# VectorE's order in the last head pairs of a multi-query attention kernel, with one projection, one key norm and two filler matmuls moved or dropped

### What does this kernel compute?

```python
xn = _layernorm(x, g_norm)                       # x: (4, 1024, 256)
q = xn @ Wq                                      # 16 heads of 128
k, v = split(xn @ Wkv)                           # one head of 128, shared
q, k = 4 * _l2norm(q * 16), 4 * _l2norm(k)
attn = softmax(einsum('bhid,bjd->bhij', q, k))
out = merge_heads(einsum('bhij,bjd->bhid', attn, v)) @ Wout
x = _layernorm(x + _layernorm(out, g_out))
gate, up = silu((x @ w_gate) * s_gate), (x @ w_up) * s_up
x = _layernorm(x + ((gate * up) @ w_down) * s_down)
```

### What does the change do?

At the start the key norm goes ahead of the last split of x on VectorE, and the two filler matmuls (AT_KEYS) ahead of the first scores are dropped. In the tail VectorE's operations are reordered: the query norm of the last pair goes behind the first p split, the sums and the fold of head 12 go later, three adds, reciprocals and folds change places, and the split of the last output weights goes behind a reciprocal. On PE the last output projection goes from behind the second gate chunk to behind the first. Apart from the two filler matmuls no operation is added or taken away.

```diff
             q_norm(0, 1)
+            k_norm(0, ps_out)
             x_split(3)
-            k_norm(0, ps_out)
             kt_split(0, ps_s[1][:, 0:OWN])
...
             p_split(n + 2)
-            sum_unit(2 * k, 2)
+            q_norm(k + 1)
             den_inverse(2 * k - 1)
             p_split(n + 3)
+            sum_unit(2 * k, 2)
+            y_add(2 * k - 1)
             sum_unit(2 * k, 3)
-            sum_fold(2 * k)
-            y_add(2 * k - 1)
-            q_norm(k + 1)
             p_split(LAST)
             for hd in range(2):
                 qt_split(k + 1, hd, ps_aux[:, hd * OWN:(hd + 1) * OWN])
+            sum_fold(2 * k)
             p_split(LAST + 1)
...
             sum_half(WHOLE + 1)
-            fold_half(WHOLE + 1)
-            wo_split(k + 1)
             out_split(WHOLE)
             y_add(2 * k)
+            fold_half(WHOLE + 1)
             p_split(LAST + 4)
             den_inverse(WHOLE)
+            wo_split(k + 1)
             p_split(LAST + 5)
...
             out_split(WHOLE + 2)
+            den_inverse(WHOLE + 2)
             y_add(WHOLE + 1)
-            den_inverse(WHOLE + 2)
             y_add(WHOLE + 2)
...
             sum_half(WHOLE + 4)
+            fold_half(WHOLE + 4)
             rows_norm(0)
-            fold_half(WHOLE + 4)
             y_add(WHOLE + 3)
...
             kv_project(1, ps_aux, range(PT, HT))
-            warm_up(AT_KEYS, ps_s[0][:, OWN:W], warm)
             scores(0)
...
                 if u == 0:
                     denominators(ITEMS - 1)
-                if u == 1:
                     project(ITEMS - 1)
```

More of the change, by code:

```diff
@@ L172, in bass_mqa_postln_swiglu_core @@
         CONSTS, F_DMAS, F_CASTS = 6, 6, 6
-        AT_START, AT_X, AT_KEYS = 11, (2, 4), 2
+        AT_START, AT_X = 11, (2, 4)
         def item_of(n):
```

### Where does the old version spend its time?

One profiled execution on the slowest core, in us unless ns is written; L12 is line 12 of the kernel. 1 busy time (PEld: TensorE's weight loads), 2 busy tenths in 40 slices (PEclk: granted clock), 3 DMA queues, 4 the chain that ended last, 5 costly groups with the idle time before them and its releaser, 6 DMA issues.

```text
span 299.9 us, 4537 instructions; the slowest of 8 cores (298.8 to 299.9 us)
## 1 busy us (share of the span) xinstructions
PE 283.6 (95%) x1699; PEld 247.1 (82%) x1699; DVE 267.0 (89%) x425; ACT 189.8 (63%) x250; POOL 32.6 (11%) x57
## 2 busy tenths in 40 slices
PE   6979999999999999999999999999989899999991
PEld 4878878887888788878887888788879798899891
DVE  3887799989997999799979997999798988889795
ACT  2467969595969596959675957594748553524560
POOL 2371200020002000200020002000200000302022
PEclk9999999999999999999999999999999999999997
DMA  5930200100020001000100010000000000000011
GB/s 149 266 76 3 65 8 1 50 22 0 0 63 9 0 3 48 22 2 0 51 20 2 0 35 2 1 0 2 1 0 2 0 2 0 3 1 0 2 35 35
DMA packets 10021, 7.37 MB, mean 25 GB/s; under 512 B 3856, under 2 KB 9488, under 8 KB 10000
## 3 DMA queue, kind: packets, MB, share of 16 engines
q1 hardware_dynamic: 9728, 7.09, 8.4%
q10 hardware_dynamic: 272, 0.00, 0.1%
HBM read 6.56 MB, written 0.52 MB: 24 GB/s over the span
## 4 chain that ended last, share of the span: by engine, by line
PE 58%; DVE 23%; issue 8%; ACT 6%; POOL 1%; DMA 1%; POOLq 0%; DVEq 0%; ACTq 0%
PE ps_out L998 18%; PE ps_s L974 15%; PE ps_aux L948 7%; DVE sum_a L583 5%; DVE acc_y L615 5%; PE ps_aux L1017 4%; PE ps_s L1096 3%; DVE p_lo L572 3%; ACT p_hi L404 2%; PE ps_aux L955 2%; ACT p L403 2%; PE ps_aux L1006 2%; DVE den L602 1%; DMA x_own<-in_L_attn_x_dram 1%; PE ps_aux L1107 1%
## 5 line engine op out<-in xcount | busy, mean ns | idle before, releaser
L403 ACT ACTIVATE p<-ps_s 128x1024 f32<-128x1024 f32 x60 | 61.8, 1030 | 44.8 <-PE ps_s L974 44.7
L572 DVE TENSOR_TENSOR p_lo<-p,p_hi 128x1024 fp32r<-128x1024 f32 x60 | 73.1, 1218 | 12.3 <-ACT p_hi L404 12.3
L404 ACT ACTIVATE p_hi<-ps_s 128x1024 fp32r<-128x1024 f32 x60 | 61.7, 1028 | 0.0
L974 PE MATMUL ps_s<-qT_lo,kT_hi 128*128 128x512 f32 (+1 forms) x152 | 54.6, 359 | 0.0
L974 PE MATMUL ps_s<-qT_hi,kT_lo 128*128 128x512 f32 (+1 forms) x152 | 54.4, 358 | 0.0
L974 PE MATMUL ps_s<-qT_hi,kT_hi 128*128 128x512 f32 (+1 forms) x152 | 54.3, 357 | 0.0
L998 PE MATMUL ps_out<-p_hi,v_lo 128*128 128x512 f32 (+1 forms) x136 | 51.9, 382 | 0.0
L998 PE MATMUL ps_out<-p_lo,v_hi 128*128 128x512 f32 (+1 forms) x136 | 50.1, 369 | 0.0
L998 PE MATMUL ps_out<-p_hi,v_hi 128*128 128x512 f32 (+1 forms) x136 | 50.0, 367 | 0.0
L974 PEld LDWEIGHTS ps_s<-qT_lo,kT_hi 128*128 128x128 f32 x152 | 28.7, 189 | 4.6
L974 PEld LDWEIGHTS ps_s<-qT_hi,kT_lo 128*128 128x128 f32 x152 | 28.7, 189 | 4.4
(11 more groups left out here) (165 smaller groups left out, 562.5 us busy)
## 6 DMA issues: line engine op xcount, KB each, us to landing
wq_raw<-in_L_attn_Wq_dram SPq DMA_DIRECT2D x8, 256.0 KB, 4.2
wo_raw<-in_L_attn_Wout_dram SPq DMA_DIRECT2D x8, 256.0 KB, 3.4
x_own<-in_L_attn_x_dram SPq DMA_DIRECT2D x2, 256.0 KB, 4.2
x_other<-in_L_attn_x_dram SPq DMA_DIRECT2D x2, 256.0 KB, 3.7
out_dram<-y SPq DMA_DIRECT2D x4, 128.0 KB, 1.7
wkv_raw<-in_L_attn_Wkv_dram SPq DMA_DIRECT2D x1, 256.0 KB, 4.8
wi_gate<-in_L_ffn_w_gate_dram SPq DMA_DIRECT2D x1, 256.0 KB, 5.1
wi_up<-in_L_ffn_w_up_dram SPq DMA_DIRECT2D x1, 256.0 KB, 5.5
```

The costliest lines, as they stand in the source:

```text
L403: act.activation(p32[n % NB][:, :], ps_s[n % 2][:, :], ACT.Exp, scale=SCALE)
L404: act.activation(p_hi[n % NB][:, :], ps_s[n % 2][:, :], ACT.Exp, scale=SCALE).then_inc(p_done, 1)
L572: nc.vector.tensor_tensor(p_lo[n % NB][:, :], p32[n % NB][:, :], p_hi[n % NB][:, :], ALU.subtract).then_inc(p_lo_done, 1)
L974: ins = pe.matmul(ps_s[n % 2][:, j * (W // per):(j + 1) * (W // per)], kT[a][:, (j0 + j) * P:(j0 + j + 1) * P], qT[k % 2][w][:, hd, q], st ...
```

### How long did it take before?

| what | before |
|---|---|
| device time, median of 3 | 302.48 us (302.33 to 302.8) |
| the profiled execution's own time | 301.83 us |
| its span, slowest core | 299.9 us |
| spans of the 8 cores | 298.8 to 299.9 us |
| PE busy | 283.6 us (95%) |
| DVE busy | 267.0 us (89%) |
| ACT busy | 189.8 us (63%) |

### What was predicted before the run?

PE was taken to set the end, standing still only where VectorE's in-order list comes late. Gains of 2.4 (tail stops), 0.2 (last projection) and 0.7 us (key norm) sum to 3.3 us, giving 299.2 us, range 298.2 to 300.9 us.

### What happened to the run time?

Faster: a run takes 1.4% less time than it did.

The changed kernel takes 298.65 us (median of five executions), before 302.48 us. The ratio to the kernel before is 0.9863, with a 95% interval of 0.9848 to 0.9879, which is 3.7 to 4.6 us less. Ratios in the experiments are to the kernel before as it ran beside each of them, so they differ a little from a quotient with 302.48 us. The profiled execution's longest span went from 299.9 to 295.9 us.

What follows compares the result with a forecast made beforehand.

Steps and rivals of the forecast that it cites:

- The two stops: PE's tail waits of 1.2 us before the last query transposes and 1.4 us before item 13's denominators, both predicted gained.
- the term of 2.4 us: Tail: predicted cap on the gains from the last query norm and the add of head 12 together, about 2.4 us.
- the first gain: Tail, last query transposes: they no longer wait for the query norm moved ahead, 1.2 us gained.
- The two terms of the cap: VectorE's tail list: it moves up by the 1.2 us query-norm gain alone, until its 1.23 us wait for ACT.
- The swap of reciprocal and add before item 15: Before the projection of item 15: PE's 0.7 us stop stays, since PE waits for both.
- The earlier last projection: Tail: the rows' norm starts sooner but the next gate chunk is pushed back; 0.2 us of the last wait gained.
- The key norm: Start: PE stood 1.58 us for it behind a split of 0.87 us; moving it up saves about 0.7 us.
- The dropped filler matmuls: Start: dropping them gives nothing, because PE then waits at the second key transposes, which stood 0.36 us already.
- The way to a slower result: Ahead of first scores: clock falls to 1.2 GHz, some 6.5 us takes twice as long, about 305.7 us; slower at 0.04.

### Why was the prediction right?

The forecast of 299.2 us was 0.55 us above the measured 298.65 us, and the gain came by the forecast ways: 3.3 us were forecast, and 3.83 us are found in PE's list from the first query transposes to the end. The main cause of the outcome: PE no longer stands in the tail for VectorE's last query norm (1.2 us) and for the add of head 12 (1.4 us), because VectorE does them before work that nobody waits for yet. (Items 13 to 18 are the halves of the last three heads.) These two moves alone, made in the kernel before, shortened PE's list from the second key transposes to the denominators of item 16 by 2.85 us, and the whole change shortened it there by 2.87 of its 3.83 us.

**The two stops: right in mechanism, too small in size.** The step that was off is the term of 2.4 us, a cap got from the first gain of 1.2 us and VectorE's wait of 1.23 us for ACT. The runs showed 2.87 us. Two things were left out.

First, a stop costs PE more than the idle time that the profile lists for it. With the query norm put back alone, PE stood 1.19 us and lost 1.40; with the add put back alone it stood 1.33 us and lost 1.50. Most of the difference is no pause of the engine but the way its records lie: in a run, these matmuls start 0.12 us apart while each record is 0.28 us long, and a stop is listed from the end of the last record. With the query norm put back the transposes start 1.48 us after the last score matmul:

```profile
220.95 0.28 PE L974 MATMUL ps_s<-qT_hi,kT_hi 128*128 128x256 f32 x1
222.43 1.07 PE L955 MATMUL ps_aux<-ident,q 128*128 128x128 f32 x8 [1.19 <-DVE q L561]
```

In the changed kernel they start 0.12 us after it:

```profile
219.78 0.29 PE L974 MATMUL ps_s<-qT_hi,kT_hi 128*128 128x256 f32 x1
219.90 1.03 PE L955 MATMUL ps_aux<-ident,q 128*128 128x128 f32 x8
```

So the first gain was 1.4 and not 1.2 us. The add that these transposes also need ends at 219.25 us, 0.65 us before them, where the forecast had about 0.7 us; it does not hold them.

Second, VectorE's list itself became shorter. Between the p split that starts at 225.64 us in the kernel before and the one that waited 1.23 us there lies the same work in both kernels, in another order. These are the ends of the stretch and the part of it around the add, in the kernel before (start us, us, instruction):

```profile
225.64 1.23 DVE L572 TENSOR_TENSOR p_lo<-p,p_hi 128x1024 fp32r<-128x1024 f32 x1 [1.03 <-ACT p_hi L404]
...
232.78 1.22 DVE L756 TENSOR_TENSOR sum_b<-p,p 128x1024 f32<-128x1024 f32 x1
234.03 0.69 DVE L763 TENSOR_TENSOR fold_b<-sum_b 128x512 f32<-128x512 f32 x1
...
235.10 0.68 DVE L597 TENSOR_TENSOR wo_lo<-wo_raw,wo_hi 128x512 fp32r<-128x512 f32 x1
235.71 0.42 DVE L608 TENSOR_TENSOR oT_lo<-ps_out,oT_hi 128x256 fp32r<-128x256 f32 x1
236.04 1.65 DVE L615 SCALAR_TENSOR_TENSOR acc_y<-ps_aux,rden,acc_y 128x256 f32<-128x256 f32 x4
...
244.38 1.22 DVE L572 TENSOR_TENSOR p_lo<-p,p_hi 128x1024 fp32r<-128x1024 f32 x1
246.84 1.23 DVE L572 TENSOR_TENSOR p_lo<-p,p_hi 128x1024 fp32r<-128x1024 f32 x1 [1.23 <-ACT p_hi L404]
```

And the same after the change:

```profile
223.49 1.23 DVE L572 TENSOR_TENSOR p_lo<-p,p_hi 128x1024 fp32r<-128x1024 f32 x1 [0.18 <-ACT p_hi L404]
...
230.63 1.22 DVE L756 TENSOR_TENSOR sum_b<-p,p 128x1024 f32<-128x1024 f32 x1
231.76 0.42 DVE L608 TENSOR_TENSOR oT_lo<-ps_out,oT_hi 128x256 fp32r<-128x256 f32 x1
232.10 1.65 DVE L615 SCALAR_TENSOR_TENSOR acc_y<-ps_aux,rden,acc_y 128x256 f32<-128x256 f32 x4
233.66 0.69 DVE L763 TENSOR_TENSOR fold_b<-sum_b 128x512 f32<-128x512 f32 x1
...
242.09 2.36 DVE L572 TENSOR_TENSOR p_lo<-p,p_hi 128x1024 fp32r<-128x1024 f32 x2
```

From the start of the one p split to that of the other it took 21.20 us before (225.64 to 246.84) and takes 19.74 us after (223.49 to about 243.23, the second of the pair that ends at 244.45). That is 1.46 us less. The lost wait is 1.32 of them: the last two p splits start 2.46 us apart before (244.38 and 246.84) and 1.14 us after, because operations in a row overlap by 0.09 us, which the listed 1.23 us leave out. Of the other 0.14 us, 0.12 come from the fold that no longer stands right behind the sum it reads: there it starts 1.25 us after the sum, and an operation that does not read the sum starts after 1.13 us.

With 1.4 us of the first gain, 1.46 us make 2.86 us. That is the measured 2.87 us seen from VectorE's side, not a second proof of it. It does bear out the idea of a cap by VectorE's list: after the change VectorE's rows show no wait from 223.49 us to the stop before the projection of item 15, and PE still stands there, 0.75 us against 0.72 before. The two terms of the cap were too small.

The prediction also said that VectorE had no gap there before the 1.23 us; it had one of 1.03 us for ACT at the p split of 225.64 us. After the change the fold of head 12 stands in it and 0.18 us are left.

**The swap of reciprocal and add before item 15 would leave its stop: right.** It is 0.72 us before and 0.75 after, since PE waits for both.

**The earlier last projection, 0.2 us: right in size, wrong in place.** Put back alone it cost 0.23 us. But the last stop, ahead of the second x2 transposes, did not shrink; it is 0.7 us in both kernels, and both engines arrive there earlier: the 16 steps to PE's down matmuls in that stretch take 2.19 us where they took 2.48, and 2.48 again with the projection put back.

**The key norm, 0.7 us: right.** Put back alone it cost 0.63 us between the first query and the second key transposes.

**The dropped filler matmuls, nothing: right.** Put back alone they left the same stretch at 9.61 us, and only changed 0.84 us of standing ahead of the second key transposes into 0.36.

**The way to a slower result did not come.** It was that the granted clock falls to the 1.2 GHz level without the filler matmuls. In the stretches from 17 to 29 us and from 29 to 219 us the granted clock is 1.00, the 2.4 GHz level, before and after. PE stood 0.93 and 0.84 us in the first of them without the fillers, and the clock did not fall. It did fall at the end: from 294 us on, with no matmul any more, it is 0.50, the 1.2 GHz level. The Trainium skill, "TensorE: Matmul & The Clock Gate", section "What's actually happening", says that the clock goes by how busy PE has been lately. The trace agrees with its 0.50 at the end, and shows no fall at the two stops.

**Not in the forecast:** 0.12 us between the denominators of items 16 and 18. The fold of item 17 ahead of the rows' norm is the likely cause, since the kernel with the two tail moves alone lacks the gain; it was not tried by itself, so this is not shown.

### What carries over to other kernels?

Where PE is busy 95% of the time and its rows still list stops for another engine's list, look at what stands in that list just ahead of the operation that ends the stop: whatever nobody waits for yet can go behind it, and two moves of this kind were worth 2.85 us of 302.48. Check that the stop is not merely handed on by looking for the next gap of the late engine; here its gaps of 1.03 and 1.23 us for ACT took up the moved work. Two filler matmuls in front of a wait cost nothing here, and taking them out gained nothing.

### What did the runs show of the hardware that was not expected?

A stop costs more than the idle time listed for it, because back to back the records overlap. On PE 1.19 and 1.33 us of listed idle cost 1.40 and 1.50 us (matmuls that start 0.12 us apart have records of 0.28 us); on VectorE 1.23 us of listed idle cost 1.32 us (p splits of 1.22 us start 1.14 us apart).

On VectorE an operation that reads the result of the one right before it starts later than one that does not. Behind a 128x1024 fp32 add (1.22 us) the reader mostly started 1.25 us after the add's start, and an operation on other data 1.13 to 1.14 us after it, over all cores and both kernels: 0.12 us, gained back where an independent operation stands between such a pair. In this kernel every such reader also waits for a semaphore of the operation it reads, and no run separates the two. The Trainium skill, "VectorE: DVE Perf Modes", section "The DRAIN you can't avoid", says that a next operation that is not held starts before the pipe has emptied; the trace agrees, with the next operation starting 1.13 us into a record of 1.22 us. The same section of the Trainium skill reports that a semaphore after each of eight copies added no time. These rows are another case, since the next operation needs the result: they show 0.12 us.
